# FFN rows kept channel-major: LayerNorm by centred weights and strip products, with three half tiles in flight

**Trace summary.** How to read it: one execution, slowest core, us unless ns; L and a number is a source line. 1 busy time by engine, 2 the same in 40 slices (tenths; PEclk the granted TensorE clock), 3 DMA queues, 4 the chain that set the end, 5 groups by cost and what they waited for, 6 DMA issues and landing times.

```text
span 1295.6 us, 30567 instructions
## 1 busy us (share of the span) xinstructions
PE 1237.8 (96%) x11725; PEld 551.5 (43%) x11725; DVE 767.5 (59%) x1825; ACT 1109.9 (86%) x1263; POOL 407.2 (31%) x1397
## 2 busy tenths in 40 slices
PE   8997999999999999999999999999999999999866
PEld 6554544334434443444433443333433334333355
DVE  6774226674656665667566564565553565664576
ACT  4664999999999999998999999999998999999533
POOL 3321225342342234223433233222431224231153
PEclk9998999999999999999999999999999999999979
DMA  5984453332432233222333132232332223220000
GB/s 172 313 305 169 138 150 100 121 123 85 131 91 87 70 113 105 88 87 86 100 100 102 53 99 87 71 102 67 113 105 70 66 70 99 70 66 6 22 1 17
DMA packets 68050, 130.14 MB, mean 100 GB/s; under 512 B 14502, under 2 KB 29884, under 8 KB 67900
## 3 DMA queue, kind: packets, MB, share of 16 engines
q1 hardware_dynamic: 63612, 123.88, 30.8%
q10 hardware_dynamic: 4288, 4.26, 1.1%
HBM read 102.94 MB, written 20.97 MB: 96 GB/s over the span
## 4 chain that ended last, share of the span: by engine, by line
PE 69%; DVE 9%; ACT 6%; issue 4%; POOL 2%; DMA 0%; ACTq 0%; DVEq 0%
PE O L1387 31%; PE S L1371 20%; PE F L209 15%; ACT probs L1314 6%; DVE feed_mem L1579 2%; DVE feed_mem L1580 2%; PE F L1437 1%; PE S L1456 1%; DVE stC L1478 1%; DVE feed_mem L1512 1%; DVE tmpC L1496 1%; DVE feed_mem L1569 1%; DVE feed_mem L1578 0%; DVE rstdC L1497 0%; PE S L1454 0%
## 5 line engine op out<-in xcount | busy, mean ns | idle before, releaser
L1314 ACT ACTIVATE probs<-S 128x1024 f32<-128x1024 f32 x1056 | 999.7, 1029 | 78.2 <-PE S L1371 56.6
L1387 PE MATMUL O<-probs,vg 128*32 128x512 f32 (+3 forms) x4608 | 523.9, 564 | 1.4 <-DVE o_turned L1531 1.4
L1371 PE MATMUL S<-q_op,k_op 64*128 64x512 f32 (+3 forms) x2304 | 374.2, 420 | 24.2 <-ACT probs L1314 16.0
L1371 PEld LDWEIGHTS S<-q_op,k_op 64*128 64x128 f32 x2304 | 184.7, 185 | 286.4 <-ACT probs L1314 194.9
L1387 PEld LDWEIGHTS O<-probs,vg 128*32 128x32 f32 x4608 | 117.4, 109 | 203.4 <-issue 190.4
L1266 POOL TENSOR_SCALAR tmpC<-mvC 128x2 f32<-128x2 f32 x84 | 19.8, 235 | 471.3 <-DVE rstdC L1488 470.2
L1293 POOL TENSOR_SCALAR_AFFINE_SELECT probs<-probs 128x512 f32<-128x512 f32 (+1 forms) x160 | 98.7, 624 | 176.1 <-ACT probs L1314 175.7
L1512 DVE TENSOR_SCALAR feed_mem<-feed_mem,rstdC,nmrC 128x256 f32<-128x256 f32 x168 | 77.1, 500 | 120.3 <-POOL nmrC L1277 116.3
L1563 DVE TENSOR_TENSOR feed_mem<-F,bffn 128x512 f32<-128x512 f32 x56 | 38.5, 688 | 139.8 <-PE F L209 139.7
L209 PE MATMUL F<-wfT,feed_mem 128*32 128x256 f32 x1792 | 118.0, 380 | 0.5 <-DVE feed_mem L1582 0.4
L1579 DVE SCALAR_TENSOR_TENSOR feed_mem<-feed_mem 128x512 f32<-128x512 f32 x126 | 102.3, 812 | 7.9 <-DVE feed_mem L1569 4.7
(11 more groups left out here) (174 smaller groups left out, 1073.0 us busy)
## 6 DMA issues: line engine op xcount, KB each, us to landing
k_op<-qk_rows SPq DMA_DIRECT2D x256, 256.0 KB, 3.6
qk_rows<-parts SPq DMA_DIRECT2D x32, 512.0 KB, 4.7
q_op<-qk_rows SPq DMA_DIRECT2D x128, 128.0 KB, 3.0
k_op<-qk_rows SPq DMA_DIRECT2D x48, 128.0 KB, 2.6
x_in<-in_L_attn_x ACTq DMA_DIRECT2D x8, 512.0 KB, 5.2
feed_mem<-in_L_attn_x SPq DMA_DIRECT2D x16, 256.0 KB, 2.9
attT<-o_div SPq DMA_DIRECT2D x126, 32.0 KB, 2.2
out<-feed_mem SPq DMA_DIRECT2D x14, 256.0 KB, 2.4
```

Of the source, the lines that this page charges most:

```text
L1314: nc.scalar.activation(probs[:, n % NP, :, :], S[:, n % NS, :, :], ACT.Exp, scale=SCALE).then_inc(exp_ok, 1)
L1371: last = nc.tensor.matmul(S[:, n % NS, a, at:at + TT - q0], k_op[mine, c % RING, pair, k0:k0 + P], q_op[mine, v % QS, pair, q0:TT], start= ...
L1387: last = nc.tensor.matmul(O[h * STRIP:(h + 1) * STRIP, q0:TT], vg[:, kb, col:col + STRIP], probs[:, n % NP, a, at:at + TT - q0], start=fir ...
```

**Timings so far.**

- median of 3 runs: 1297.34 us (1296.79 to 1297.77)
- span of the profiled execution: 1295.6 us
- TensorE busy: 1237.8 us (96%)
- ScalarE busy: 1109.9 us (86%)
- VectorE busy: 767.5 us (59%)
- GpSimd busy: 407.2 us (31%)
- chain that ended last: share of TensorE: 69%
- same: VectorE / ScalarE / GpSimd: 9% / 6% / 2%

**Task.**

```python
h = x                                    # x: 1 x 4096 x 256, after attention and a LayerNorm
for blk in range(3):
    i0, i1 = (2 * blk, 2 * blk + 1)
    y = _qlora_linear(h, qweights[i0], scales[i0], biases[i0], lora_a[i0], lora_b[i0])
    mu = mean(y, axis=-1); var = mean(square(y - mu), axis=-1)
    y = (y - mu) * rsqrt(var + EPS) * ln_gamma[blk] + ln_beta[blk]
    y = gelu(y, approximate=False)
    y = _qlora_linear(y, qweights[i1], scales[i1], biases[i1], lora_a[i1], lora_b[i1])
    h = y + h
```

**Modification.** In tiles 0 to 6 the first layer of a block now gives channels on partitions, as the second does. Its weights and bias are centred over the output channels (VectorE subtracts the row mean while it evacuates the fold), so the mean of a token is zero without a pass over it. GpSimd squares the result; TensorE sums the squares over channels by products with a 32-wide block of ones, in strips, so that strip s holds the sums of tokens 64s to 64s+63; VectorE takes the root of 128 x 64 values; GpSimd spreads the four rows to all partitions by four partition broadcasts; VectorE multiplies and applies gamma and beta. The buffers of the feed become three lanes of a half tile each, and a half tile waits for the one three before it. Tile 7 keeps its way. The plan gets new entries for these parts. Cut to its core:

```diff
+LANES = 3
+def half_before(t, k, n):
+    j = 2 * t + k - n
+    return (j // 2, j % 2) if j >= 0 else None
+def lane(t, k):
+    return (0, LANES, 1, LANES + 1)[k] if t == NT - 1 else (2 * t + k) % LANES
...
-POOL_PARTS = ("rs", "sq")
-ROOT_POOL, SQUARE_POOL = 3.1, 1.3
+POOL_PARTS = ("rs", "sq", "ysq", "spread")
+POOL_TIMES = {"rs": 3.1, "sq": 1.3, "ysq": 1.3, "spread": 1.1}
...
-        parts += [(f"evac{m}", 0.8, 0.45, (f"first{m}",)), (f"ln{m}", 1.75, 1.05, (f"evac{m}",)), (f"rs{m}", 1.9, 1.9, (f"ln{m}",)),
-                  (f"norm{m}", 0.8, 0.6, (f"rs{m}",)), (f"copy{m}", 0.95, 0.45, (f"turn{m}",)), (f"sq{m}", 0.72, 0.0, (f"copy{m}",)),
+        parts += [(f"evac{m}", 0.75, 0.0, (f"first{m}",)), (f"ysq{m}", 0.72, 0.0, (f"evac{m}",)), (f"var{m}", 0.5, 0.0, (f"turn{m}",)),
+                  (f"rt{m}", 1.9, 0.0, (f"var{m}",)), (f"spread{m}", 1.1, 0.0, (f"rt{m}",)), (f"scale{m}", 1.5, 0.0, (f"spread{m}",)),
+                  (f"sq{m}", 0.72, 0.0, (f"scale{m}",)),
...
-            found = [(ENDING, t - 1, k, pieces(ENDING, t - 1) - 1)] if 0 < t < NT - 1 else [("evac_fold", FOLDS - 1, 0)] if not t else []
+            prior = half_before(t, k, LANES) if t < NT - 1 else None
+            found = [] if t == NT - 1 else [("result",) + prior] if prior else [("evac_fold", FOLDS - 1, 0)]
...
-        one = 0.86 if name == "fold" else 0.6 if name.startswith("turn") else 0.432
+        one = 0.86 if name == "fold" else 0.6 if name == "turn_x" or name.startswith("turn") and t == NT - 1 else 0.27 if name.startswith("turn") else 0.432
...
+                        elif name.startswith("ysq"):
+                            nc.gpsimd.tensor_tensor(half_of(2, t, k), half_of(3, t, k), half_of(3, t, k), ALU.mult).then_inc(pool_ok[lane(t, k)], 1)
+                        elif name.startswith("spread"):
+                            for s in range(P // STRIP):
+                                last = nc.gpsimd.partition_broadcast(half_of(2, t, k)[:, s * STATS:(s + 1) * STATS], of_root(t, k, 1)[s * STRIP:s * STRIP + 1, :])
+                                link(lane(t, k), last)
+                            pool.sem_inc(pool_ok[lane(t, k)], 1)
...
+                    elif name.startswith("turn") and name != "turn_x" and t < NT - 1:
+                        squares = half_of(2, t, k).rearrange("p (c n) -> p c n", c=NC)
+                        for c in range(NC):
+                            for s in range(P // STRIP):
+                                last = nc.tensor.matmul(into[s * STRIP:(s + 1) * STRIP, 0:STATS], ones[:, :], squares[:, c, s * STATS:(s + 1) * STATS],
+                                                        start=(c == 0), stop=(c == NC - 1), skip_group_check=True)
...
-                    elif name.startswith("second") and name != ENDING:
+                    elif name.startswith("second") and name != ENDING or name.startswith("first") and t < NT - 1:
...
-                        emptied(t, k, nc.vector.tensor_copy(dst[:, :, :].rearrange("p c o -> p (c o)"), F[:, :]))
+                        if t % 2 == 0:
+                            emptied(t, s, nc.vector.tensor_copy(dst[:, :, :].rearrange("p c o -> p (c o)"), F[:, :]))
+                            continue
+                        link(s, nc.vector.reduce_sum(rowm[:, :], F[:, :].rearrange("p (c o) -> p c o", c=NC), AX.X))
+                        link(s, nc.vector.tensor_scalar(rowm[:, :], rowm[:, :], -1.0 / C, None, ALU.mult))
+                        emptied(t, s, nc.vector.tensor_tensor(dst[:, :, :], F[:, :].rearrange("p (c o) -> p c o", c=NC), bcast(rowm[:, :], C), ALU.add))
...
+                    if name.startswith("evac") and m is not None:
+                        emptied(t, s, nc.vector.tensor_tensor(half_of(3, t, k).rearrange("p (c n) -> p c n", c=NC), in_channels(name, t, k),
+                                                              bcast(b1c[:, m * NC:(m + 1) * NC], HT), ALU.add))
+                    elif name.startswith("var"):
+                        v, r = of_root(t, k, 0), of_root(t, k, 1)
+                        link(s, nc.vector.tensor_scalar(v, F[:, 0:STATS], 1.0 / C, EPS, ALU.mult, ALU.add))
+                        emptied(t, s, nc.vector.tensor_scalar(r.bitcast(I32), v.bitcast(I32), -0.5, RSQRT_SEED, ALU.mult, ALU.add))
+                    elif name.startswith("rt"):
+                        refined(s, of_root(t, k, 1), of_root(t, k, 2), of_root(t, k, 0), of_root(t, k, 3)).then_inc(dve_ok[s], 1)
+                    elif name.startswith("scale"):
+                        z = own_t(zT, t, k)
+                        link(s, nc.vector.tensor_tensor(z, half_of(3, t, k).rearrange("p (c n) -> p c n", c=NC),
+                                                        half_of(2, t, k)[:, 0:HT].unsqueeze(1).to_broadcast([P, NC, HT]), ALU.mult))
                         for c in range(NC):
                             col = m * NC + c
-                            last = nc.vector.tensor_scalar(zT[:, c, toks(t, k)], in_channels(name, t, k)[:, c, :], halved[:, col:col + 1],
+                            last = nc.vector.tensor_scalar(z[:, c, :], z[:, c, :], halved[:, col:col + 1],
                                                            halved[:, BLK * NC + col:BLK * NC + col + 1], ALU.mult, ALU.add)
...
+                def refined(s, r, w, v, a):
+                    link(s, nc.vector.tensor_tensor(w, r, r, ALU.mult))
+                    link(s, nc.vector.scalar_tensor_tensor(w, w, -0.5, v, ALU.mult, ALU.mult))
+                    link(s, nc.vector.scalar_tensor_tensor(r, w, 1.5, r, ALU.add, ALU.mult))
+                    link(s, nc.vector.tensor_tensor(w, r, r, ALU.mult))
+                    link(s, nc.vector.tensor_tensor(a, w, v, ALU.mult))
+                    link(s, nc.vector.tensor_scalar(w, a, 0.375, -1.25, ALU.mult, ALU.add))
+                    link(s, nc.vector.tensor_tensor(w, w, a, ALU.mult))
+                    return nc.vector.scalar_tensor_tensor(r, w, 1.875, r, ALU.add, ALU.mult)
```

More of the change, by code:

```diff
@@ L881 @@
 FEEDS = {"turn_x": "norm_x", "first0": "copy_x", **{f"first{m}": f"add{m - 1}" for m in range(1, BLK)},
-         **{f"turn{m}": f"norm{m}" for m in range(BLK)}, **{f"second{m}": f"gelu{m}" for m in range(BLK)}}
+         **{f"turn{m}": f"ysq{m}" for m in range(BLK)}, **{f"second{m}": f"gelu{m}" for m in range(BLK)}}
+FEEDS_LAST = {**FEEDS, **{f"turn{m}": f"norm{m}" for m in range(BLK)}}
 def runs_on(name, t, k):
@@ L983, in plan @@
                     found.append(chain)
-                if name == ("sc_att" if t == NT - 1 else "add_x") and t:
-                    found.append(("store", t - 1, h))
+                if name == ("sc_att" if t == NT - 1 else "add_x") and prior:
+                    found.append(("store",) + prior)
                 chain = (name, t, k)
-                time = (SQUARE_POOL if name.startswith("sq") else ROOT_POOL if t < NT - 1 else 2.0 if name.startswith("rs") else 0.8) if eng == "POOL" else short if t == NT - 1 else time
+                if eng == "POOL":
+                    time = POOL_TIMES["rs" if name.startswith("rs") else name.rstrip("012")] if t < NT - 1 else 2.0 if name.startswith("rs") else 0.8
+                elif t == NT - 1:
+                    time = short
                 item((name, t, k), eng, time, found, -1 if eng == "SP" else 1 if deps[0] in STEPS else 2)
@@ L1024, in shape_of @@
     def shape_of(x):
-        return "score" if x[0] == "score" else "full" if x[0].startswith("turn") or len(x) == 4 and x[1] == NT - 1 else "strips"
+        return "score" if x[0] == "score" else "full" if x[0] == "turn_x" or len(x) == 4 and x[1] == NT - 1 else "strips"
     def switch(x):
@@ L1113, in attend_and_feed, with lane_of @@
     parts_after = [{name: after for name, _, _, after in parts_of(t)} for t in range(NT)]
+    def lane_of(x):
+        return 0 if x[0] in ("fold", "evac_fold") else lane(x[1], x[2])
     done = {}
     for e in ("PE", "DVE", "ACT", "POOL"):
-        total = [0] * 4
+        total = [0] * (LANES + 2)
         for x in order[e]:
             if len(x) == 3 and not x[0].startswith("gelu") or len(x) == 4 and x[3] == pieces(x[0], x[1]) - 1:
-                total[x[2]] += 1
-                done[x[:3]] = total[x[2]]
+                s = lane_of(x)
+                total[s] += 1
+                done[x[:3]] = total[s]
     place = {x[:3]: n for n, x in enumerate(x for x in order["PE"] if len(x) == 4 and x[3] == 0 and x[1] < NT - 1)}
@@ L1136, in attend_and_feed @@
         attT = sb("attT", [P, AS, NC, TT])
-        zT, hT = (g["feed_mem"][:, n * NC * TT:(n + 1) * NC * TT].rearrange("p (c t) -> p c t", c=NC) for n in range(2))
-        u, y = (g["feed_mem"][:, n * NB * C:(n + 1) * NB * C].rearrange("p (b c) -> p b c", c=C) for n in range(2, 4))
+        EACH = NC * HT
+        flat = [[g["feed_mem"][:, (2 * n + s) * EACH:(2 * n + s + 1) * EACH] for s in range(2)] + [g["qkv_mem"][:, n * EACH:(n + 1) * EACH]] for n in range(4)]
```

(128 more changed lines are left out.)

165 lines of the change are left out of this document (80 added, 85 removed).

**Outcome.** New time over old: 1.2298, so slower.

| | before | after |
|---|---|---|
| median | 1297.07 us (4 runs) | 1595.97 us (1593.51 to 1598.75, 4 runs) |
| ratio to before, 95% interval | | 1.2298 [1.2283, 1.2313] |
| span of the profiled execution | 1295.6 us | 1591.8 us |
| TensorE busy / idle | 1237.8 / 57.8 us | 1282.9 / 308.9 us |
| ScalarE busy | 1109.9 us | 1110.0 us |

The change made the kernel 23% slower. No engine has much more work. Of the 296.2 us that the span grew, 251.1 are idle time of TensorE (308.9 - 57.8) and 45.1 are its busy time (1282.9 - 1237.8).

What follows compares the result with a forecast made beforehand. The prediction took TensorE to bound 200 to 1200 us; 16 us from cheaper strip products plus a third of 14 us from switching made about 20 us saved, with about 1 us given back at the start: 1278 us, range 1262 to 1318.

Steps and rivals of the forecast that it cites:

- three half tiles in flight should hide a modest error: Feed of tiles 0 to 6: three half tiles in flight absorb a modest error in the static order's times; no size given.
- the plan's 1.1 us for the spread: GpSimd, off the path: the static order allots 1.1 us for four partition broadcasts, which nothing in the trace shows.
- The way to the other side: Slower, chance 0.33: broadcasts take 1 us or more, squares and gates come late, 42 stalls of 1 us, about 1320 us.
- TensorE as the bound: Between 200 and 1200 us TensorE bounds the stage, busy 198.5 of 200 us; up to about 60 us saveable with effect.
- The size of the saving: TensorE work in the bound stage: strip products for transposes and fewer array switches save together about 20 us.
- A strip sum in place of a turn: FFN of tiles 0 to 6: 42 four-transpose steps of 0.66 us become strip products of 0.27 us, saving 16 us.
- going from strips to the full array and back: TensorE weight loads: switching costs up to 0.34 us a step, another 14 us at most, of which a third is counted.

**Why the prediction was wrong.**

**The main cause.** The forecast was 1278 us and faster; the kernel took 1595.97 us. Each time the order goes from GpSimd's ordinary arithmetic to the partition broadcasts GpSimd stands 6.1 us, and 7.4 us when it goes back (29 pairs in the trace). MODIFY_POOL_CONFIG in its sequencer ahead of both is read as a change of the code that it runs. With ordinary copies in place of the broadcasts, everything else as changed, the kernel took 1302.26 us: 294 of the 299 us lost are this change of code. With the broadcasts kept and GpSimd's arithmetic on tiles 0 to 6 moved to VectorE, so that the code changes once each way, it took 1285.62 us. With one unused broadcast ahead of each of the 42 FFN roots of tiles 0 to 6 in the kernel before, that kernel took 1656.98 us.

**The step that failed: "three half tiles in flight should hide a modest error".** The forecast took the plan's 1.1 us for the spread as near enough, with no row of the profile behind it. The broadcasts alone are near it (four in 1.73 us); the error sat ahead of them and behind, 13.5 us in sum, and was not modest. Nor did the third half tile hide it: the engines' order is fixed ahead, so an instruction placed for an early result holds up all that stands behind it, scores and exponentials of attention too. When the plan was given 7.7 and 8.3 us for the spread and the square after it, the time was 1426.9 us, 169 us less, with the operations and the number of changes of code the same. The 130 us that stay lie mostly behind the last exponential, in feed work that this order no longer ends under attention.

**The way to the other side was named, but priced wrong.** The forecast gave it a third of the chances and 1320 us: broadcasts of 1 us or more and 42 stalls of 1 us. Late squares did stop TensorE, once for 11.9 us, but its largest sum of waits was for exponentials (118.0 us, up to 21.7 us at once). TensorE's idle time grew by 251 us, not by 42, and its busy time by 45 us at a mean granted clock of 0.85 to 0.91 in the stretches of 200 us between 200 and 1400 us, where the kernel before has 0.99 to 1.00 between 200 and 1200 us. A broadcast of 1 us was imagined, where it takes 0.37 us; what costs is going over to it from arithmetic and back.

**TensorE as the bound: right for the kernel before, and borne out where the code hardly changes.** In the kernel of 1285.62 us, with GpSimd's arithmetic on VectorE, TensorE is busy 197.3 us between 400 and 600 us, as before (198.5), and what it saves shows in the time: busy 1224.5 against 1237.8 us, 13.3 us less, and the span 11.6 us shorter.

**The size of the saving: too large.** A strip sum in place of a turn was priced at 0.27 us, as one 128-wide strip product, so that 42 of them saved 42 x 0.39 = 16 us. The 0.27 us is the length of a single record; four strip products side by side leave eight records, and by the busy time of the same group before (23.7 us for 608 records) such a round took 0.31 us. The sum of two 64-wide rounds takes 0.42 us (17.5 us over 42), which leaves 42 x 0.24 = 10 us. For going from strips to the full array and back about 5 us were counted; all that TensorE's busy time lost beside the 10 is 3.3 us, and its idle time did not fall (57.8 us before, 59.5 us in the kernel of 1285.62 us). So even where GpSimd's code changes once each way, the span is 11.6 us shorter and not 20.

**What stays open.** With copies in place of the broadcasts the kernel was 5 us slower than before, with squares and roots on VectorE 11 us faster. The first keeps GpSimd's queue as the change has it, and its TensorE idles 8 us more than the second's (67.7 against 59.5 us) and is busy 8 us more; which part of GpSimd's queue does that was not separated. Nor was the kernel before run with its own squares and roots on VectorE, so how much of the 11 us is owed to that move, and how much to the new way of normalising, stays open.

**What to carry to other kernels.**

An operation that no trace has shown yet is priced with its neighbours on the engine: on GpSimd, look for idle time "issue" with MODIFY_POOL_CONFIG ahead of an instruction, and count the changes between kinds of operation in the order, not the operations. If such an operation is wanted, give the engine nothing of the other kind beside it: here that turned 1595.97 us into 1285.62. Where every engine's order is fixed by a table of times, a wrong entry is paid on all engines; an entry that no trace bears out belongs at the head of the list of risks, and its price counts what stands behind it in the fixed order.

**What the runs showed that was not expected.**

- GpSimd's broadcast across partitions of a 64-wide row takes 0.37 us, but 6.1 us pass ahead of the first after arithmetic and 7.4 us ahead of the next arithmetic; between broadcasts and causal masks there is no such pause: where 168 broadcasts shared the long stage with the masks alone, the trace has one change of code in and one out.
- Eight products 64 columns wide in four strips take 0.42 us a step: the record of a 64-wide one is 222 ns where that of a 128-wide one was 273, so here half the columns was not half the time.
- A GpSimd that is idle for 73% of the span set the time; and adding 42 unread broadcasts of 0.37 us to the kernel before made it 360 us longer, with GpSimd idle for 75%.
